# Routed attention block on eight cores: the router's logits turned by VectorE in 32x32 blocks instead of by TensorE

**Profiler page.** How to read it: one execution, slowest core, us unless ns; L and a number is a source line. 1 busy time by engine, 2 the same in 40 slices (tenths; PEclk the granted TensorE clock), 3 DMA queues, 4 the chain that set the end, 5 groups by cost and what they waited for, 6 DMA issues and landing times.

```text
span 194.9 us, 2174 instructions; the slowest of 8 cores (193.0 to 194.9 us)
## 1 busy us (share of the span) xinstructions
PE 184.2 (95%) x836; PEld 150.3 (77%) x836; DVE 121.8 (63%) x202; ACT 68.7 (35%) x116; POOL 52.3 (27%) x48
## 2 busy tenths in 40 slices
PE   6698799959999999999999999999999999999993
PEld 5486688837888888888888888888888888888893
DVE  1568858996312224444795688999563699962241
ACT  3427363623133421221452666654311297000000
POOL 1465901970000000054340145530000078500000
PEclk9889799999999999999999999999999999999999
DMA  5898800000000000009995000184000101021111
GB/s 112 288 304 301 282 16 0 0 0 0 3 0 0 2 0 0 3 24 217 216 252 152 3 0 0 26 252 152 3 0 0 56 0 56 3 108 54 54 54 54
DMA packets 7434, 14.84 MB, mean 76 GB/s; under 512 B 1408, under 2 KB 1920, under 8 KB 7296
## 3 DMA queue, kind: packets, MB, share of 16 engines
q1 hardware_dynamic: 6272, 10.52, 16.7%
q0 software_dynamic: 1152, 4.19, 9.0%
HBM read 12.61 MB, written 2.10 MB: 75 GB/s over the span
## 4 chain that ended last, share of the span: by engine, by line
PE 83%; DVE 9%; DMA 4%; POOL 1%; SPq 1%; ACT 1%; issue 0%
PE ps L714 54%; PE ps L824 23%; DVE xn L473 6%; DMA xn<-x 4%; PE ps L739 2%; PE ps L778 2%; DVE st L464 1%; PE ps L726 1%; POOL rstd L305 1%; DVE h_lo L456 1%; POOL rstd L303 1%; PE ps L799 1%; PE ps L806 0%; PE ps L786 0%; PE ps L792 0%
## 5 line engine op out<-in xcount | busy, mean ns | idle before, releaser
L824 PE MATMUL ps<-V_hi,PT_hi 128*128 128x512 f32 (+1 forms) x72 | 26.6, 370 | 0.0
L824 PE MATMUL ps<-V_hi,PT_lo 128*128 128x512 f32 (+1 forms) x72 | 26.4, 366 | 0.0
L824 PE MATMUL ps<-V_lo,PT_hi 128*128 128x512 f32 (+1 forms) x72 | 26.4, 366 | 0.0
L714 PE MATMUL ps<-yT_hi,xnT_hi 128*128 128x512 f32 x64 | 25.3, 396 | 0.0
L714 PE MATMUL ps<-yT_hi,xnT_lo 128*128 128x512 f32 x64 | 25.2, 394 | 0.0
L714 PE MATMUL ps<-yT_lo,xnT_hi 128*128 128x512 f32 x64 | 25.2, 394 | 0.0
L328 POOL DMA_INDIRECT rows<-expert_table,expert x8 | 8.8, 1101 | 50.9 <-DVE expert L545 42.1
L341 POOL TENSOR_TENSOR total<-total,st_keys 128x512 f32<-128x512 f32 x12 | 18.1, 1506 | 8.9 <-ACT st_keys L404 8.2
L389 ACT ACTIVATE st_keys<-ps 128x512 f32<-128x512 f32 x16 | 9.6, 599 | 28.3 <-PE ps L714 27.3
L456 DVE TENSOR_TENSOR PT_lo<-st_keys,PT_hi 128x512 fp32r<-128x512 f32 x16 | 18.8, 1191 | 0.0
L602 DVE SCALAR_TENSOR_TENSOR xn<-ps,rden,xn 128x512 f32<-128x512 f32 (+1 forms) x9 | 6.2, 688 | 14.7 <-PE ps L824 14.7
(11 more groups left out here) (109 smaller groups left out, 366.8 us busy)
## 6 DMA issues: line engine op xcount, KB each, us to landing
xres<-x SPq DMA_DIRECT2D x1, 2048.0 KB, 10.6
out<-xres SPq DMA_DIRECT2D x7, 256.0 KB, 2.0
wk_raw<-Wk SPq DMA_DIRECT2D x4, 256.0 KB, 6.9
xn<-x SPq DMA_DIRECT2D x2, 512.0 KB, 8.0
w1g_raw<-W1g SPq DMA_DIRECT2D x4, 256.0 KB, 9.7
xn<-x SPq DMA_DIRECT2D x1, 1024.0 KB, 12.1
wv_raw<-WvT SPq DMA_DIRECT2D x1, 1024.0 KB, 11.0
wq_raw<-Wq SPq DMA_DIRECT2D x3, 256.0 KB, 7.6
```

Of the source, the lines that this page charges most:

```text
L714: mm = pe.matmul(dst, stat(a, k), mov(m, k), start=(k == 0 and s == 0), stop=(k == KC - 1 and s == 2))
L824: mm = pe.matmul(dst, PT[n][a][:, c, first:first + P], V[m][:, c, cols], start=(c == 0 and s == 0), stop=(c == NT - 1 and s == 2))
```

**Starting point.**

| | before |
|---|---|
| device time, median of 3 runs | 197.04 us (196.8 to 197.08) |
| profiled execution, its own time | 196.71 us |
| span of its slowest core | 194.9 us (cores: 193.0 to 194.9) |
| TensorE matmul busy | 184.2 us, 95% |
| VectorE busy | 121.8 us, 63% |
| ScalarE busy | 68.7 us, 35% |
| GpSimd busy | 52.3 us, 27% |
| share of the chain that ended last | TensorE 83%, VectorE 9%, DMA 4% |

**Task.**

```python
def attn(x, Wq, Wk, Wv):                 # x: (8, 1024, 512) over all cores
    q, k, v = x @ Wq.T, x @ Wk.T, x @ Wv.T
    weights = softmax(q @ k.T / sqrt(512))
    return weights @ v

def routed(flat):                        # 16 experts, hidden width 256
    routing_scores = relu(flat @ W1 + b1) @ W2 + b2
    gate = sigmoid(tanh(flat @ Wg1 + bg1) @ Wg2 + bg2)
    expert_probs = softmax(routing_scores * gate)
    top_idx = argmax(expert_probs)
    return flat * expert_scales[top_idx] + expert_biases[top_idx]

xn = layernorm(x)
out = x + attn(xn, Wq, Wk, Wv) * silu(routed(xn))
```

**Patch.** VectorE reads each logits bank straight from PSUM with eight transposes of 32x32 blocks (two groups of 32 rows, times four groups of 32 tokens, each instruction covering the four tiles of 128 tokens) and writes them to Z. The copy to R, the four transposes on TensorE and the copy to Z are gone, and with them R and two semaphores. All eight transposes of a half are issued at the place of the old first copy. What reads Z waits for 16 increments of one semaphore.

```diff
-            R = sb("R", [P, BANK], F32, dies)
@@
-            def copy_logits(half):
+            def turn_logits(half):
+
+                tiles = slice(half * TH, (half + 1) * TH)
                 dve.wait_ge(r_full, half + 1)
-                dve.tensor_copy(R[:], ps[:, ROUTER_BANKS[half], :]).then_inc(r_copied, 1)
-
-            def copy_turned_logits(half):
-                dve.wait_ge(rt_full, half + 1)
-                src = ps[:, ROUTER_BANKS[half], :].rearrange("p (t r) -> p t r", t=TH)
-                dve.tensor_copy(Z[:, half * TH:(half + 1) * TH, :], src[:, :, 0:2 * LO]).then_inc(z_copied, 1)
+                for part in range(2):
+                    rows_of = slice(part * LO, (part + 1) * LO)
+                    src = ps[rows_of, ROUTER_BANKS[half], :].rearrange("p (t c) -> p t c", t=TH)
+                    for g in range(P // LO):
+                        toks = slice(g * LO, (g + 1) * LO)
+                        dve.transpose(Z[toks, tiles, rows_of], src[:, :, toks]).then_inc(z_turned, 1)
@@
-                dve.wait_ge(z_copied, NH)
+                dve.wait_ge(z_turned, NH * 2 * (P // LO))
@@
                     if u == last_h[half] + 1:
-                        copy_logits(half)
-                    if u == last_h[half] + 2:
-                        copy_turned_logits(half)
+                        turn_logits(half)
@@
-            def turn_logits(half):
-                pe.wait_ge(r_copied, half + 1)
-                for t in range(TH):
-                    mm = pe.transpose(ps[:, ROUTER_BANKS[half], t * P:(t + 1) * P], R[:, t * P:(t + 1) * P], ident[:])
-                mm.then_inc(rt_full, 1)
@@
-                for half in range(NH):
-                    if u == last_h[half] + 2:
-                        turn_logits(half)
```

More of the change, by code:

```diff
@@ L195, in routed_attention_block @@
         r_full = sem("r_full")
-        r_copied = sem("r_copied")
-        rt_full = sem("rt_full")
-        z_copied = sem("z_copied")
+        z_turned = sem("z_turned")
         z_ready = sem("z_ready")
```

**Estimate beforehand.** The prediction took TensorE to bound the kernel where the change acts. It took 0.88 us for the removed transposes off 197.04 us, with about zero given back by VectorE: about 196.2 us, range 195.7 to 196.9 us.

**After the run.** New time over old: 0.9963, so close to no change.

| | before | changed |
|---|---|---|
| device time, median | 197.09 us | 196.43 us |
| ratio to the kernel before, 95% interval | | 0.9963 (0.9948 to 0.9978) |
| TensorE instructions | 836 | 828 |
| VectorE busy | 121.8 us | 124.8 us |

The kernel is faster by 0.37%, which is 0.73 us of 197.09 us. The interval goes from 0.43 to 1.02 us.

A forecast was written before the change was run, and what follows sets the result against it.

The forecast's parts named there:

- The sum, 2 x 0.44 = 0.88 us: TensorE's chain of waits: both groups of logits transposes, at 48.17 and 72.42 us, leave it, taking 0.88 us off the end.
- VectorE's term: VectorE's added transposes before routing, estimated at 2.2 us per half, fit its room, so it gives back about zero.
- The prediction's other margin: Between VectorE's last row maximum, ending at 102.12 us, and TensorE's transposes of the maxima at 103.51 us: 1.4 us slack.
- The rival, a lower granted clock: Slowest core, without pauses between long matmuls, held one clock step lower: gain eaten, 197.1 us; no separate chance given.

**Why the prediction was right, and where one term was too large.**

**The main cause.** The kernel became 0.73 us shorter (ratio 0.9963, 0.9948 to 0.9978) because eight transposes left TensorE's queue, which is the bound. TensorE works through a list of units of 12 matmuls each (for each half of the tokens four units h, the hidden layers, and four units y, x times a product of weights; then scores and values) without a pause from about 43 us to the end, and the transposes' two pieces of 0.44 us stood in the chain that ended last. With four transposes of other data put back per half, waiting for nobody and read by nobody, the ratio was 0.9997 (0.9968 to 1.0027) and the chain was again that of the kernel before. With sixteen per half the two pieces grew from 0.44 to 1.75 us, and TensorE's time from the first unit y to its end was 3.4 us longer than with none. So it was TensorE's time that was saved, at 0.109 us for each transpose, and not the handoffs between VectorE and TensorE. Those had never made TensorE wait.

**The sum, 2 x 0.44 = 0.88 us, was about 0.15 us too large.** The prediction took the pieces out of the chain and left everything else as long as it was. The device time alone does not show the difference, as its interval (0.43 to 1.02 us) has 0.88 us in it; the stretches of TensorE's work do. The first half came out as the prediction assumed: from the first unit y to the second half's first unit h, 15.69 us became 15.24 us, 0.45 us less. The second half gave only 0.27 us: 137.59 us became 137.32 us, as means of the eight cores. There the matmuls come in one of two spacings. Twelve take 2.75 us or 2.80 us, for stretches of whole units. In the kernel before, the units y behind the four transposes took 2.75 to 2.76 us even where the one ahead took 2.80 us. In the changed kernel nothing interrupts, and on five of eight cores the longer spacing goes on through units y, where the same 144 matmuls take 33.57 us instead of 33.43; on the other three they take 33.38 or 33.39 us. As a mean over the cores that is about 0.09 us. With TensorE's transposes back and VectorE's kept they took 33.44 us. That the shorter spacing comes behind the interruption is what every trace with it shows on its undisturbed cores. Another 0.06 us lies ahead of the second half's transposes, where the prediction looked for no change at all: its four units h took 12.38 us as a mean of the cores before and 12.44 us after. The term is right where the spacing is equal: on a core with VectorE's transposes doubled all units h and y kept 2.75 us, and TensorE's time from the second half's first unit h to its last matmul was 137.08 us, against 137.52 to 137.55 us on the cores of the kernel before with the same spacing, 0.44 to 0.46 us less. Why there are two spacings stays open: that core had no interruption, and the units h also took 12.44 us instead of 12.35 us on some cores of the kernel before.

**VectorE's term, about zero, held for its room.** The prediction estimated 0.28 us for a transpose and 2.2 us for eight; they took 0.31 us each and 2.68 us for eight, since each began only when the one before had ended. It allowed three times its estimate, 6.7 us, before routing would be late. With each transpose issued four times a half took 7.3 us, and TensorE's 138 us from the second half's first unit h to the end were 137.23 to 137.43 us, against 137.20 to 137.46 us with the change alone. The room is at least that large, larger than the prediction's reasoning suggested, because a late start of routing is made up in VectorE's waits for ScalarE: routing started 2.5 us late and gave the experts' numbers 0.1 us late. The prediction's other margin, 1.4 us between VectorE's last row maximum and TensorE's transposes of the maxima, was read on one core. From the end of the maximum to the start of the transposes it is 1.2 us on most cores, and it shrinks where gathered rows land late: on one core of the kernel before, where one gather took 11.4 us to land and not 7.3 to 9.9 us, it was 0.1 us, and on two cores with transposes put back on TensorE, four or sixteen per half, TensorE waited there and was 0.36 and 0.61 us later, with a clock of 1.00. No core of the changed kernel's trace did so (1.2 us on all eight).

One thing may still be VectorE's: the second half's units h took 12.35 us on 11 of 16 undisturbed cores of the kernel before and on 3 of 38 where VectorE turned the logits, with or without transposes on TensorE, and else 12.43 us or more. That VectorE's transposes do this is not shown, and issuing them four times made it no longer.

**The rival, a lower granted clock, did not come.** It said that a TensorE without those pauses might be held one step lower, for 197.1 us. The slowest core's mean granted clock was 0.986 as a mean of 39 undisturbed executions of the changed kernel, and 0.986 in 29 of the kernel before on another chip. Dips to half the clock are there in every kernel. Between the first unit y and the second half's first unit h, where VectorE is late with h_lo and TensorE waits 2.2 us, some cores fall to half the clock: four of eight with the change, two and three of eight in two traces of the kernel before, two of six and four of eight with four transposes per half put back, six of eight with sixteen. Every core has that wait, and why only some fall is not shown. Core 2 of the changed kernel is one of them. Its windows (us; busy us of each engine with its instructions; granted clock; DMA):

```profile
40.00:44.00 4.00, 1.82 (x8) 0.97 (x6) 4.00 (x4) 0.60 (x1) 2.47 (x1) 1.00 0.00 0
44.00:48.00 4.00, 4.00 (x16) 3.16 (x16) 3.65 (x8) 1.19 (x2) 0.00 (x0) 0.64 0.00 0
48.00:54.00 6.00, 6.00 (x26) 4.91 (x26) 2.64 (x7) 1.20 (x2) 0.00 (x0) 0.96 0.00 0
```

The same stretch of core 7 has a clock of 1.000:

```profile
44.00:48.00 4.00, 4.00 (x19) 3.30 (x18) 3.42 (x10) 0.60 (x1) 0.00 (x0) 1.00 0.00 0
```

TensorE was busy for 1.82 of 4 us ahead of the fall. In the dip, matmuls started every 0.43 us instead of 0.23 us, and the core's time from the first unit y to the second half's first unit h was 16.79 us instead of 15.25 us. So a dip here, one step of 0.009 in a core's mean clock, costs 1.5 us. The prediction had 0.9 us for a step, from cores of the kernel before with a clock of 0.982 and a span of 194.5 to 194.9 us; some of these dips came before 25 us, where TensorE also waits for other engines. The Trainium skill's page "TensorE: Matmul & The Clock Gate" (section "What's actually happening") knows two levels, 1.2 and 2.4 GHz, set by how busy TensorE has been; the spacing in and out of the dip, 0.43 and 0.23 us, is near to such a ratio of two. The dips cost more than the whole gain, 1.5 us against 0.7 us, and are there with and without the change. Cores without any dip differ too, 192.4 to 193.7 us in one execution of the kernel before. This is why the gain is seen in many runs and not in one.

**What to carry to other kernels.**

Where one engine works without a pause to the end, count only what leaves its queue, and take its price from the chain of waits (0.109 us for a transpose here), not from the duration of one instruction (0.272 us). Work moved to an engine that waits for others in the same stretch costs nothing until it has used up those waits: here VectorE took 1.6 us more per half, and with 4.7 us on top of that TensorE was no later. A margin read on one core is not that of the slowest: the 1.2 us before the transposes of the row maxima on one core was 0.1 us on another core of the same execution. A gain of 0.4% is smaller than the difference between two cores of one execution, so compare the same stretch on cores of the same clock.

**What the runs showed of the hardware.**

A transpose on TensorE had a duration of 0.270 to 0.273 us but took 0.109 us of the queue, four or sixteen in a row alike. The Trainium skill's page "TensorE: Matmul & The Clock Gate" (section "Part 4: PE-mode transpose") gives about 275 ns for a 128x128 transpose in one kernel's context (beside a longer time for bf16 in isolation); the traces agree for the duration, here with fp32, and the time at the end went by the smaller figure.

VectorE's transposes of 32x128 into Z came every 0.34 us when each wrote to another group of 32 partitions than the one before. Copies of a transpose into other tiles of the same group came every 0.20 us. In the kernel with each transpose issued four times, at the change of group the next one began at 46.03 us, just as the last ended (45.76 + 0.26 = 46.02 us). Within a group the next one began before the last had ended, also behind a transpose into Z, which counts a semaphore: 0.24 us after its start, with a duration of 0.31 us. So it was the change of group, not the semaphore, that went with the waiting. The Trainium skill's page "VectorE: DVE Perf Modes" (section "Two Vector instructions with no wait between them") says that an instruction whose output starts in another quadrant than the last one's is held until all earlier ones have finished. At the changes of group the trace agrees. No run here changed the order of the groups, so it was not measured whether eight transposes sorted by group of output would be quicker in this kernel; two neighbours of one output group would then read different groups of 32 partitions of the bank.

Matmuls of 128x512 kept one of two spacings over whole units, 2.75 or 2.80 us for twelve, and changed between them at short interruptions (four transposes, two matmuls of another group). The first eight units of scores ran at 2.79 or 2.80 us, on every undisturbed core, also where the unit y ahead had taken 2.75 us and nothing stood between. This was not expected, and it took about 0.15 us of the 0.88.
